# A new order of attention's steps on four engines, and new places for the side work of its last batch

### Which function is being tuned?

```python
x = L0_attn_x                                   # (8, 256, 512) float32
x = x + _L0_attn_ref(_layernorm(x), wq, wk, wv, wo)
x = x + _L0_ffn_ref(_layernorm(x), gate_q, gate_s, up_q, up_s, down_q, down_s)
x = x + _L1_attn_ref(_layernorm(x), ...)
x = x + _L1_ffn_ref(_layernorm(x), ...)

# _L0_attn_ref
q = _apply_rotary((x @ wq).reshape(b, s, 32, 16), cos, sin)
k = _apply_rotary((x @ wk).reshape(b, s, 32, 16), cos, sin)
v = (x @ wv).reshape(b, s, 32, 16)
scores = einsum('bqhd,bkhd->bhqk', q, k) * scale       # causal mask
out = einsum('bhqk,bkhd->bqhd', softmax(scores), v).reshape(b, s, 512)
return out @ wo
```

### What was edited?

The lists of TensorE, VectorE and ScalarE are written in a new order; GpSimd's list is unchanged. The loop runs the same steps as before. The side work that `beside` adds to batch 7 and to the steps after it is now read from three tables, with other places for each piece; the first two transposes there get a wait on the banks that they use (`banks_free`), since they stand at another step. In the tables one `turn.k`, `stats.k`, `norm.k`, `low.k` or `high.k` stands for two tiles of 128 tokens.

```diff
--- before.py
+++ after.py
@@ -159,36 +159,34 @@
 
 
         TENSOR_STEPS = steps("""
-            flip.0 flip.1 score.3 at.0 flip.2 score.4 score.5 proj.0.1.0 turn.0.0.0.0 o.0.0 o.0.1 proj.0.1.1
-            at.1 flip.3 score.6 flip.4 score.7 turn.0.0.0.1 flip.5 score.8 o.1.0 turn.0.0.1.0 turn.0.0.1.1
-            o.1.1 proj.0.2.0 proj.0.2.1 pv.0 flip.6 score.9 turn.0.1.0.0 turn.0.1.0.1 out.0 flip.7 flip.8 pv.1
-            turn.0.1.1.0 score.10 score.11 out.1 turn.0.1.1.1 flip.9 pv.2 xt.0 out.2 score.12 flip.10 xt.1
-            flip.11 score.13 score.14 flip.12 score.15 proj.1.0.0 proj.1.0.1 flip.13 score.16 flip.14
-            proj.1.1.0 pv.3 score.17 flip.15 score.18 flip.16 score.19 out.3 proj.1.1.1 turn.1.0.0.0 pv.4
-            flip.17 score.20 flip.18 score.21 turn.1.0.0.1 turn.1.0.1.0 out.4 flip.19 score.22 turn.1.0.1.1
-            pv.5 proj.1.2.0 turn.1.1.0.0 proj.1.2.1 flip.20 out.5 score.23 turn.1.1.0.1 turn.1.1.1.0 flip.21
-            pv.6 flip.22 turn.1.1.1.1 out.6 next-proj.0.0.0 next-score.0 next-score.1 flip.23 next-score.2
-            next-proj.0.0.1 pv.7 out.7
+            flip.0 proj.0.1.0 at.0 score.3 flip.1 flip.2 score.4 score.5 o.0.0 o.0.1 turn.0.0.0.0 flip.3 flip.4
+            at.1 proj.0.1.1 score.6 o.1.0 score.7 turn.0.0.0.1 turn.0.0.1.0 flip.5 o.1.1 turn.0.0.1.1 proj.0.2.0
+            score.8 proj.0.2.1 turn.0.1.0.0 pv.0 flip.6 score.9 turn.0.1.0.1 out.0 flip.7 score.10 turn.0.1.1.0
+            pv.1 flip.8 flip.9 out.1 turn.0.1.1.1 xt.0 score.11 flip.10 pv.2 score.12 score.13 xt.1 proj.1.0.0
+            flip.11 out.2 score.14 proj.1.0.1 flip.12 score.15 flip.13 pv.3 flip.14 score.16 score.17 proj.1.1.0
+            out.3 flip.15 score.18 proj.1.1.1 turn.1.0.0.0 pv.4 flip.16 score.19 turn.1.0.0.1 turn.1.0.1.0 flip.17
+            score.20 turn.1.0.1.1 proj.1.2.0 flip.18 out.4 flip.19 score.21 turn.1.1.0.0 pv.5 score.22 proj.1.2.1
+            flip.20 out.5 flip.21 turn.1.1.0.1 turn.1.1.1.0 score.23 flip.22 pv.6 turn.1.1.1.1 next-proj.0.0.0
+            out.6 next-score.0 flip.23 next-proj.0.0.1 pv.7 next-score.1 next-score.2 out.7
         """)
         VECTOR_STEPS = steps("""
-            flip.1 score.3 flip.2 stack.0.0.0 at.0 score.4 score.5 o.0.1 stack.0.0.1 rope.0.1 score.6 at.1
-            score.7 score.8 stats flip.4 flip.5 norm o.1.1 stack.0.1.0 stack.0.1.1 score.9 out.0 turn.0.1.0.0
-            turn.0.1.0.1 flip.7 flip.8 out.1 turn.0.1.1.0 score.10 turn.0.1.1.1 score.11 score.12 flip.10 xt.0
-            flip.11 xt.1 score.13 score.14 out.2 score.15 rope.1.0 score.16 flip.13 flip.14 score.17
-            stack.1.0.0 score.18 stack.1.0.1 out.3 score.19 flip.16 rope.1.1 flip.17 out.4 score.20 score.21
-            stack.1.1.0 stack.1.1.1 score.22 flip.19 turn.1.1.0.0 flip.20 out.5 turn.1.1.0.1 turn.1.1.1.0
-            score.23 turn.1.1.1.1 flip.22 out.6 next-score.0 flip.23 next-score.1 next-score.2 next-rope.0.0
-            out.7
+            at.0 score.3 stack.0.0.0 score.4 flip.1 flip.2 o.0.1 stack.0.0.1 score.5 at.1 rope.0.1 score.6 stats
+            score.7 o.1.1 norm stack.0.1.0 score.8 flip.4 flip.5 stack.0.1.1 turn.0.1.0.0 score.9 out.0 flip.7
+            score.10 turn.0.1.0.1 turn.0.1.1.0 flip.8 out.1 turn.0.1.1.1 score.11 xt.0 flip.10 score.12 score.13
+            xt.1 out.2 flip.11 score.14 rope.1.0 score.15 flip.13 score.16 flip.14 score.17 stack.1.0.0 score.18
+            out.3 stack.1.0.1 rope.1.1 flip.16 score.19 score.20 flip.17 stack.1.1.0 out.4 flip.19 score.21
+            score.22 stack.1.1.1 turn.1.1.0.0 flip.20 out.5 turn.1.1.0.1 turn.1.1.1.0 score.23 turn.1.1.1.1 flip.22
+            out.6 next-score.0 flip.23 next-score.1 out.7 next-score.2 next-rope.0.0
         """)
         SCALAR_STEPS = steps("""
-            flip.0 at.0 stack.0.0.0 stack.0.0.1 score.3 score.4 mask.1 score.5 turn.0.0.0.0 at.1 flip.3
-            turn.0.0.0.1 turn.0.0.1.0 score.6 score.7 mask.2 score.8 stack.0.1.0 turn.0.0.1.1 stack.0.1.1 vals.0
-            pv.0 flip.6 turn.0.1.0.0 turn.0.1.0.1 score.9 pv.1 mask.3 turn.0.1.1.0 turn.0.1.1.1 flip.9 pv.2
-            score.10 xt.0 score.11 score.12 xt.1 mask.4 flip.12 score.13 score.14 score.15 score.16 mask.5 pv.3
-            stack.1.0.0 stack.1.0.1 flip.15 score.17 score.18 score.19 mask.6 pv.4 turn.1.0.0.0 flip.18
-            turn.1.0.0.1 turn.1.0.1.0 stack.1.1.0 turn.1.0.1.1 stack.1.1.1 score.20 score.21 turn.1.1.0.0 mask.7
-            pv.5 vals.1 score.22 turn.1.1.0.1 turn.1.1.1.0 pv.6 turn.1.1.1.1 flip.21 score.23 next-score.0
-            next-score.1 next-mask.0 pv.7 next-score.2
+            flip.0 at.0 stack.0.0.0 score.3 score.4 stack.0.0.1 mask.1 flip.3 at.1 score.5 turn.0.0.0.0 score.6
+            turn.0.0.0.1 turn.0.0.1.0 mask.2 stack.0.1.0 score.7 turn.0.0.1.1 stack.0.1.1 score.8 vals.0
+            turn.0.1.0.0 pv.0 flip.6 turn.0.1.0.1 score.9 turn.0.1.1.0 pv.1 score.10 mask.3 turn.0.1.1.1 xt.0
+            score.11 pv.2 flip.9 xt.1 score.12 score.13 mask.4 score.14 flip.12 score.15 stack.1.0.0 pv.3 mask.5
+            stack.1.0.1 score.16 score.17 score.18 flip.15 turn.1.0.0.0 pv.4 turn.1.0.0.1 turn.1.0.1.0 mask.6
+            stack.1.1.0 score.19 turn.1.0.1.1 flip.18 stack.1.1.1 score.20 score.21 pv.5 turn.1.1.0.0 vals.1
+            score.22 turn.1.1.0.1 turn.1.1.1.0 mask.7 flip.21 turn.1.1.1.1 pv.6 score.23 next-score.0 pv.7
+            next-mask.0 next-score.1 next-score.2
         """)
         GPSIMD_STEPS = steps("""
             rope.0.1 stats rope.1.0 rope.1.1 next-rope.0.0
@@ -673,8 +671,13 @@
         def tail_free(pe):
             pe.wait_ge(tl_free, 4 * B)
 
+        def banks_free(pe, n):
+            for g in range(2):
+                if fr(("turn", 0, 1, 1, g)) == n:
+                    fr_wait_read(pe, B - 1, ("turn", 0, 1, 1, g))
+
         att.sync, att.gpsimd, att.scalar, att.vector, att.tensor = sync, gpsimd, scalar, vector, tensor
-        att.tail_free = tail_free
+        att.tail_free, att.banks_free = tail_free, banks_free
         return att
 
 
@@ -721,6 +724,21 @@
 
 
 class TokenPhase:
+
+    TENSOR_BESIDE = {
+        "score.14": "turn.0", "flip.20": "turn.1", "flip.23": "turn.2", "end.at.0": "turn.3",
+        "end.o.0.1": "turn.4", "end.o.1.0": "turn.5", "end.o.1.1": "gate.0",
+    }
+    VECTOR_BESIDE = {
+        "at.0": "stats.0", "score.6": "stats.1", "score.7": "stats.2", "flip.13": "stats.3",
+        "out.3": "low.0", "flip.20": "stats.4", "flip.22": "low.1", "flip.23": "stats.5", "out.7": "low.2",
+        "end.at.0": "low.3", "end.at.1": "low.4 scale.0 low.5",
+    }
+    SCALAR_BESIDE = {
+        "turn.0.1.0.0": "norm.0", "turn.0.1.1.1": "norm.1", "mask.5": "high.0", "score.20": "norm.2",
+        "score.22": "high.1", "score.23": "codes.0 norm.3", "pv.7": "high.2 codes.1",
+        "end.at.0": "high.3 norm.4 norm.5", "end.at.1": "high.4 codes.2 high.5",
+    }
 
     def __init__(self, nc, ctx, X, PB, ident, d, out):
         put, sem = alloc(nc, ctx)
@@ -1023,23 +1041,15 @@
             nc.scalar.copy(self.HTH[e][:, cols], PB[bank][:, cols]).then_inc(self.s_hth, 1)
 
         def beside(step):
-            if step in ("xt.0", "xt.1"):
-                t = 2 * int(step[-1])
-                norm(0, t)
-                norm(0, t + 1)
-            highs = ("score.15", "pv.4", "score.21", "score.23", "end", "end.at.0")
-            norms = ("pv.3", "flip.18", "pv.5", "score.23")
-            if step in highs:
-                n = 2 * highs.index(step)
-                high(n // 4, n % 4, 5)
-                high(n // 4, n % 4 + 1, 6)
-            if step in norms:
-                n = 2 * norms.index(step)
-                norm(n // 4 + 1, n % 4)
-                norm(n // 4 + 1, n % 4 + 1)
-            ends = ("end", "end.at.0", "end.at.1")
-            if step in ends:
-                codes(ends.index(step))
+            for kind, k in steps(self.SCALAR_BESIDE.get(step, "")):
+                if kind == "norm":
+                    norm(k // 2, 2 * k % 4)
+                    norm(k // 2, 2 * k % 4 + 1)
+                elif kind == "high":
+                    high(k // 2, 2 * k % 4, 5)
+                    high(k // 2, 2 * k % 4 + 1, 6)
+                elif kind == "codes":
+                    codes(k)
             if step == "end.at.1":
                 act.wait_ge(self.s_cst, 48)
                 nc.scalar.activation(self.cdis[:, :], self.disc[:, :], ACT.Exp, scale=-1.0).then_inc(self.s_cd, 1)
@@ -1266,21 +1276,17 @@
             nc.vector.tensor_tensor(x, x, PB[bank][:, :], ALU.add).then_inc(self.s_y, 1)
 
         def beside(step):
-            pairs = ("stats", "norm", "xt.0", "xt.1", "rope.1.0", "rope.1.1")
-            if step in pairs:
-                n = pairs.index(step)
-                stats(n // 2, (n % 2 * 2, n % 2 * 2 + 1))
-                if n % 2:
-                    moments(n // 2)
-            lows = ("flip.14", "out.4", "out.5", "flip.23", "end", "end.at.0")
-            if step in lows:
-                n = 2 * lows.index(step)
```

(36 more changed lines are left out.)

### What did one profiled run look like?

How to read it: one execution, slowest core, us unless ns; L and a number is a source line. 1 busy time by engine, 2 the same in 40 slices (tenths; PEclk the granted TensorE clock), 3 DMA queues, 4 the chain that set the end, 5 groups by cost and what they waited for, 6 DMA issues and landing times.

```text
span 1384.3 us, 22301 instructions
## 1 busy us (share of the span) xinstructions
PE 1322.0 (95%) x8113; PEld 1096.2 (79%) x8113; DVE 894.3 (65%) x1645; ACT 773.9 (56%) x1579; POOL 356.5 (26%) x263
## 2 busy tenths in 40 slices
PE   6899999999999978999999999999999999999996
PEld 5788888888888756788788787777888888888885
DVE  5988888888888877756866877767522232223445
ACT  4888787877878786656656766632211221223332
POOL 3111000101000105666666776501110120110000
PEclk8999999999999999999999999999999999999998
DMA  4100000000000113001201300100010010000001
GB/s 158 62 32 1 1 0 0 0 0 0 0 0 0 35 45 106 16 1 35 88 1 44 117 16 1 31 31 24 23 46 1 11 58 0 23 1 0 31 32 61
DMA packets 15495, 39.24 MB, mean 28 GB/s; under 512 B 2240, under 2 KB 2624, under 8 KB 14912
## 3 DMA queue, kind: packets, MB, share of 16 engines
q1 hardware_dynamic: 15424, 38.30, 8.4%
HBM read 34.10 MB, written 4.19 MB: 28 GB/s over the span
## 4 chain that ended last, share of the span: by engine, by line
PE 76%; DVE 13%; ACT 5%; issue 3%; POOL 1%; DMA 1%; SPq 0%; DVEq 0%; ACTq 0%; POOLq 0%
PE PB L63 16%; PE PB L65 16%; PE PB L64 16%; PE PB L1523 6%; PE PB L1525 6%; PE PB L621 4%; PE PB L578 2%; DVE anmx L481 2%; DVE taPT L487 2%; PE PB L638 2%; DVE taKTT L473 2%; ACT taPR L385 1%; PE PB L606 1%; DVE tT L1164 1%; DVE X L1181 1%
## 5 line engine op out<-in xcount | busy, mean ns | idle before, releaser
L1164 DVE SCALAR_TENSOR_TENSOR tT<-PB,tsgu,tT 128x512 f32<-128x512 f32 x224 | 157.8, 745 | 100.7 <-PE PB L1525 93.1
L887 POOL TENSOR_TENSOR tT<-tT 128x512 f32<-128x512 f32 x112 | 171.6, 1532 | 143.9 <-DVE tT L1164 143.9
L976 ACT ACTIVATE tT<-PB,tsgu 128x512 f32<-128x512 f32 x224 | 141.9, 685 | 113.7 <-PE PB L1525 108.3
L385 ACT ACTIVATE taPR<-PB,anmx 128x128 f32<-128x128 f32 (+1 forms) x512 | 177.0, 431 | 38.2 <-DVE anmx L481 35.8
L1523 PE MATMUL PB<-tXTH,tQ 128*128 128x512 f32 x448 | 177.2, 395 | 9.4 <-DVE tT L1164 7.1
L1525 PE MATMUL PB<-tXTL,tQ 128*128 128x512 f32 x448 | 174.7, 390 | 0.0
L1359 DVE TENSOR_TENSOR tHF<-PB,tSG 128x512 f32<-128x512 f32 x40 | 27.7, 692 | 180.8 <-PE PB L65 180.8
L316 POOL TENSOR_TENSOR taRA<-taRA,taRB 128x512 f32<-128x512 f32 x31 | 39.8, 1284 | 386.3 <-DVE taRB L456 386.3
L481 DVE TENSOR_REDUCE anmx<-PB 128x2 f32<-128x512 f32 (+1 forms) x192 | 127.1, 684 | 13.0 <-PE PB L600 6.2
L63 PE MATMUL PB<-tXTH,tGUH 128*128 128x512 f32 x320 | 125.2, 391 | 0.0
L65 PE MATMUL PB<-tXTH,tGUL 128*128 128x512 f32 x320 | 124.6, 389 | 0.0
(11 more groups left out here) (179 smaller groups left out, 3183.1 us busy)
## 6 DMA issues: line engine op xcount, KB each, us to landing
tRGI<-in_gu SPq DMA_DIRECT2D x14, 512.0 KB, 4.3
tRG<-in_gu SPq DMA_DIRECT2D x10, 512.0 KB, 3.6
X<-in_x SPq DMA_DIRECT2D x8, 512.0 KB, 3.5
X<-in_wqkvo SPq DMA_DIRECT2D x4, 1024.0 KB, 7.4
out<-X SPq DMA_DIRECT2D x8, 512.0 KB, 2.8
tRDI<-in_d SPq DMA_DIRECT2D x14, 256.0 KB, 2.8
tSC<-in_sd SPq DMA_DIRECT2D x14, 256.0 KB, 4.1
tRD<-in_d SPq DMA_DIRECT2D x10, 256.0 KB, 3.3
```

The costliest lines, as they stand in the source:

```text
L385: ins = nc.scalar.activation(PR[:, j, h * w:(h + 1) * w], SC[j][:, h * w:(h + 1) * w], ACT.Exp, bias=nmx[:, j, h:h + 1])
L887: nc.gpsimd.tensor_tensor(t[:, 0, :], t[:, 0, :], t[:, 1, :], ALU.add).then_inc(self.s_sum, 1)
L976: nc.scalar.activation(self.T[:, m % 4, p, :], PB[k][:, :], ACT.Identity, scale=self.sgu[:, c:c + 1]).then_inc(self.s_ta, 1)
L1164: nc.vector.scalar_tensor_tensor(t, PB[k][:, :], self.sgu[:, c:c + 1], t, ALU.mult, ALU.add).then_inc(self.s_tv, 1)
```

### How long did it take before?

| what | us |
|---|---|
| median of 3 runs | 1389.02 (1386.71 to 1389.09) |
| profiled execution, its own time | 1386.13 |
| span of its trace | 1384.3 |
| TensorE matmuls busy | 1322.0 (95%) |
| VectorE busy | 894.3 (65%) |
| ScalarE busy | 773.9 (56%) |
| GpSimd busy | 356.5 (26%) |

### Did it help?

Change in run time: -1.2%.

| | before | after |
|---|---|---|
| median of the timed runs, us | 1388.05 (4 runs) | 1370.22 (4 runs, 1369.48 to 1372.66) |
| ratio, 95% interval | | 0.9875 (0.9858 to 0.9892) |
| span of the trace, us | 1384.3 | 1370.9 |
| one looped batch, us | 60.06 | 57.77 |
| loop starts (flip.0 of batch 1), us | 93.6 | 93.9 |

The change made the kernel 1.25% faster. The lower rows are start times of matmuls in the two traces. They place the gain: between the loop's first step and the first step behind it 13.6 us go (360.15 to 346.52 us), which is 2.3 us in each of six looped batches. The loop itself starts 0.4 us later (93.57 and 93.94 us). From the loop's end to the first product of the next block takes 66.5 us before and 67.5 us after, the rest of the kernel 864.1 and 862.9 us.

A forecast was written before the change was run, and what follows sets the result against it. The prediction took TensorE as nearly the limit in attention's repeated batches. It summed 1389 - 7 (seven batches) - 2 (last batch and tail) = 1380 us and predicted 1381 us, range 1371 to 1392 us.

The forecast's parts named there:

- the stretch without projections: In each attention batch, 9.5 us from TensorE's transposes at 234.25 us until scores restart at 244.02 us; some 1.5 us lost.
- matmul records hide part of the loss: In attention's repeated batches, matmul records overlap, so the profile's waits of some 10 us miss part of TensorE's loss.
- If two thirds of the loss comes back, seven batches return 7 x 1.0 = 7 us: Attention batches: of some 1.5 us lost per batch without projections, 1.0 us returns in each of seven, 7 us.
- some 10 us: The sum of the profile's own waits from 100 to 480 us, in attention's repeated batches.
- The term for the last batch, 2 us: Last batch and tail: moved side work, and transposes in gaps of the output products, give back perhaps 2 us.
- the prediction's own doubt: Last batch and tail, 420 to 560 us: most of TensorE's 16 us idle is a dependent chain no order can shorten.
- The other side that it named: Attention batches: the same four queues block in other places; 1 us lost in each of seven gives 1396 us; slower 0.20.

### Why was the prediction wrong: the right mechanism, less than half of its size?

**The main cause.** TensorE is the limit in the looped batches, and it had four short waits in each, because VectorE or ScalarE owed it a result and its list had no other work at that place. Three stood in the stretch without projections. One stood at the batch's end, where TensorE waited 0.7 us for ScalarE's copy of the last unit's output. The new order covers all four: one looped batch takes 57.77 us instead of 60.06, and from the start to the end of the loop 13.6 us go, where the two spans (1384.34 and 1370.87 us) differ by 13.5 us (the changes in all other parts cancel). With only the first 26 steps of TensorE's list, the 29 behind them and the last 9 in the new order, and the other engines' lists to match, the batch takes 57.79 us and the kernel 1373.81 us against 1386.90, a ratio of 0.9913 where the whole change has 0.9875. The traces don't show where the rest of the change, some 0.4%, comes from; the looped batches aren't the place.

**Where it was right.** It said that TensorE was nearly the limit, that matmul records hide part of the loss, that the stretch without projections loses some 1.5 us a batch, and that projections placed earlier would cover it. The three waits there cost 0.67, 0.37 and 0.44 us from start to start, 1.5 us together. The stretch went from 15.66 to 14.27 us; put back alone in the kernel after, it took 15.83 us. One reading of the rows was off, and nothing hangs on it: ScalarE is busy for 53 to 57 of 70 us, not 53 to 56.

**The step that failed: "If two thirds of the loss comes back, seven batches return 7 x 1.0 = 7 us".** Six looped batches returned 13.6 us. The stretch returned 1.4 us a batch, nearly its whole loss, and not 1.0; that is 8.3 us in six batches. The end of the batch was left out, though its row was among those read: seven waits of up to 0.7 us, 4.5 us in all, for ScalarE's copy. That row was counted into "some 10 us" and not asked what it was worth in one batch. The end became 0.7 us shorter (6.76 to 6.06 us), 4.2 us in six batches. The first 26 steps became 0.2 us shorter and the late part 0.05 us, together 1.3 us in six. On the other side, seven batches were counted and six gained in the traces. Batch 0 gained 3.2 us in its middle and end and lost 3.2 us in its head, where the granted clock was 0.50 from 49 to 52 us; the kernel before had 1.00 there.

**The term for the last batch, 2 us, was not there.** From the loop's end to the first feed-forward product it took 66.5 us before and 67.5 us after. With only the new places of the side work, in the old order, this part was 4.4 us longer and the kernel 0.25% slower. This agrees with the prediction's own doubt, that most of that idle time is a dependent chain.

**The other side that it named was real, but only for half a change.** It said that the four queues might block in other places. With the new order in the last nine steps of the batch alone they did: the batch took 60.80 us and the kernel 1391.41 us, 0.52% slower. With the middle new too and the first 26 steps old, the kernel was 0.22% slower. The wait moves to the first step that now lacks cover, here flip.1 of the next batch, which came 0.65 us later; with the projection proj.0.1.0 ahead of flip.1 it is gone.

On such repeating gaps the Trainium skill, "Perfetto Trace Analysis", section "Optimization Strategy", says that the same gap recurring on the engine that should be saturated can be a sign of too little memory for the next tile. Here the gap recurred, 0.7 us once a batch, but the runs closed it with the same banks and buffers, by order alone. The Trainium skill says in the same section that a kernel whose busiest engine changes over time may gain from interleaving those regimes. The middle agrees with it: before the change VectorE was the busier one from 234 to 246 us (11.5 of 12 us against TensorE's 11.2), and with projections between flips and scores the stretch is 1.4 us a batch shorter.

### What carries over to other kernels?

Where several in-order lists are tied by semaphores, cut a loop's period at points where both orders have done the same steps, and compare start to start: this shows the part of a wait that wait rows and busy shares leave out. A wait row of 0.7 us that occurs once a batch was worth its size times the number of batches here, where that engine is the limit, so ask it of every row. Cover a hand-over (product, copy, transpose) with work that needs nothing new, and move the matching steps on all lists and across the loop's edge together; half of such a move can be slower than none.

### What did the runs show of the hardware?

A wait costs TensorE more than its row says. The rows of the four waits have 0.7, 0.4, 0.2 and 0.2 us; from start to start the same steps came 0.74, 0.67, 0.37 and 0.44 us later than in the kernel after.

Behind three of these waits nothing more is lost: the steps that had waited took 0.31, 0.41 and 0.34 us to the next start, and 0.34, 0.44 and 0.32 us without the wait. Only behind out.7, where the loop's list begins again, there is more. Before the change out.7 starts after its wait at 213.15 us and flip.0 0.57 us later; in the kernel after, without the wait, flip.0 starts 0.35 us behind out.7 (209.11 and 209.46 us). In the loop's last batch, from which it goes on to batch 7, the same two take 0.34 us with the wait and 0.22 us without it. So the loop's edge costs 0.13 us in a kernel that doesn't wait there and 0.23 us in one that does.

The looped batches repeat very exactly, 60.06 us four times in a row before and 57.75 to 57.79 us after, at a granted clock of 1.00.
